# Two-layer graph network: the order of SyncE's two requests in the second layer

**Profiler page.** One profiled execution on the slowest core, in us unless ns is written; L12 is line 12 of the kernel. 1 busy time (PEld: TensorE's weight loads), 2 busy tenths in 40 slices (PEclk: granted clock), 3 DMA queues, 4 the chain that ended last, 5 costly groups with the idle time before them and its releaser, 6 DMA issues.

```text
span 3282.3 us, 80682 instructions
## 1 busy us (share of the span) xinstructions
PE 2522.7 (77%) x21341; PEld 1924.9 (59%) x21342; DVE 2581.4 (79%) x4954; ACT 2359.8 (72%) x5435; POOL 2255.3 (69%) x2290
## 2 busy tenths in 40 slices
PE   5777778777777777777777877488888888788887
PEld 3555555555555555555555555366666766666666
DVE  7999999999999999999999999755455545555555
ACT  4788878888878888787887888466565656666664
POOL 7677777777777777777777777456556556666663
PEclk9899999999999999999999999699898889999998
DMA  3222222222222222222222222233233333333332
GB/s 98 55 76 72 70 73 69 75 74 71 74 70 75 72 71 73 71 74 70 74 72 70 74 72 71 53 94 100 86 93 93 92 93 93 93 93 96 94 100 73
DMA packets 202600, 259.55 MB, mean 79 GB/s; under 512 B 113983, under 2 KB 176224, under 8 KB 202208
## 3 DMA queue, kind: packets, MB, share of 16 engines
q1 hardware_dynamic: 130434, 216.39, 18.9%
q0 software_dynamic: 72128, 42.69, 8.4%
HBM read 165.67 MB, written 93.22 MB: 79 GB/s over the span
## 4 chain that ended last, share of the span: by engine, by line
POOL 32%; issue 23%; DMA 15%; PE 14%; DVE 9%; ACT 4%; POOLq 1%; DVEq 1%; SPq 1%; ACTq 0%
POOL z_split L491 24%; DMA z_split<-table,idx 9%; POOL z_split L538 8%; DMA idx<-in_src_gathered 6%; PE last_bank L911 5%; DVE space_edges L1214 4%; PE banks L944 3%; ACT space_keys L607 3%; PE win_bank L763 3%; DVE space_edges L1207 2%; PE banks L854 2%; DVE space_edges L1199 1%; POOLq L516 1%; PE win_bank L929 1%; SPq L443 1%
## 5 line engine op out<-in xcount | busy, mean ns | idle before, releaser
L491 POOL DMA_INDIRECT z_split<-table,idx x1568 | 1513.1, 965 | 509.1 <-issue 471.3
L538 POOL DMA_INDIRECT z_split<-table,idx x686 | 699.3, 1019 | 443.1 <-DMA idx<-in_src_gathered 235.0
L854 PE MATMUL banks<-w_sb,space_edges 128*128 128x256 f32 x3136 | 774.2, 391 | 137.5 <-DVE space_edges L1214 132.2
L854 PEld LDWEIGHTS banks<-w_sb,space_edges 128*128 128x128 f32 x3136 | 592.2, 195 | 287.8 <-ACT space_edges L584 97.4
L763 PE MATMUL win_bank<-onehot,space_keys 128*32 128x128 f32 x3136 | 408.4, 287 | 352.0 <-issue 336.3
L763 PEld LDWEIGHTS win_bank<-onehot,space_keys 128*32 128x32 f32 x3136 | 343.3, 115 | 429.5 <-issue 420.8
L714 ACT ACTIVATE space_edges<-banks 128x1188 bf16<-128x1188 f32 x297 | 344.0, 1160 | 294.8 <-PE banks L944 282.4
L607 ACT ACTIVATE space_keys<-z_split,sh 128x24 f32<-128x24 f32 x1568 | 342.7, 301 | 254.5 <-DMA z_split<-table,idx 254.5
L592 ACT ACTIVATE space_edges<-neg_iota,neg_loc 128x128 f32<-128x128 f32 x1568 | 477.6, 395 | 0.7 <-DVE fallback_rows L1108 0.7
L944 PE MATMUL banks<-space_keys,is_part 128*128 128x396 bf16 x1782 | 431.6, 354 | 32.4 <-DVE space_keys L1445 22.4
L714 ACT ACTIVATE space_nodes<-banks 128x1188 bf16<-128x1188 f32 x297 | 343.9, 1161 | 143.2 <-PE banks L944 127.5
(11 more groups left out here) (141 smaller groups left out, 3003.6 us busy)
## 6 DMA issues: line engine op xcount, KB each, us to landing
pre_table<-space_nodes SPq DMA_DIRECT2D x96, 891.0 KB
space_edges<-pre_table SPq DMA_DIRECT2D x48, 891.0 KB
space_nodes<-pre_table SPq DMA_DIRECT2D x48, 891.0 KB, 4.5
z_split<-table,idx POOLq DMA_INDIRECT x2254
space_keys<-in_edge_t SPq DMA_DIRECT2D x196, 128.0 KB
idx<-in_src SPq DMA_DIRECT2D x196, 4.0 KB
sh<-in_sh SPq DMA_DIRECT2D x196, 16.0 KB
table<-h_split SPq DMA_DIRECT2D x5, 384.0 KB, 2.3
```

Of the source, the lines that this page charges most:

```text
L491: pool.indirect_dma_start(out=z[j][:, t, :], out_offset=None, in_=table_dram, in_offset=bass.IndirectOffsetOnAxis(ap=idx[j][:, t:t + 1], a ...
L538: pool.indirect_dma_start(out=z_split[u][:, t, :], out_offset=None, in_=table_2, in_offset=bass.IndirectOffsetOnAxis(ap=idx[u][:, t:t + 1] ...
L854: mm = pe.matmul(w_ps[q][:, t, :], hid[q][:, t * P:(t + 1) * P], w2_sb[:, :], start=True, stop=True)
```

**Old kernel.**

| what | value |
|---|---|
| time, median of 3 runs | 3283.82 us (3282.05 to 3290.01) |
| time of the profiled execution | 3284.03 us |
| its span | 3282.3 us |
| TensorE matmul busy | 2522.7 us, 77% |
| VectorE busy | 2581.4 us, 79% |
| ScalarE busy | 2359.8 us, 72% |
| GpSimd busy | 2255.3 us, 69% |
| mean granted TensorE clock | 0.944 |
| share of GpSimd in the chain that ended last | 32% |
| share of DMA in that chain | 15% |

**Task.**

```python
h = jnp.maximum(_layernorm(x), 0.0)
neigh = jax.ops.segment_sum(h[src], dst, num_segments=12500)
x = x + (1.0 + eps) * h + neigh
```

**Modification.** In the loop over pairs, SyncE asked for the list of pair i and then, after a wait for the sums, for the stored counts of pair i. Now it asks for the list of pair i+1 before it waits for the sums that free the buffer for the counts of pair i. The list of pair 2 is asked for ahead of the loop, and the last two pairs stand behind it. The waits and the transfers themselves are the same.

```diff
-            with sp.Fori(1, PAIRS // 2) as n:
+            def idx_in(i, u, gathers):
+                sp.wait_ge(s_z[1][u], 16 * GATHERED * gathers)
+                sp.dma_start(idx[u][:, 0:GATHERED], src_gathered[i, :, :]).then_inc(s_idx[1][u], 16)
+
+            def pre_in(i, u):
+                sp.wait_ge(s_counted, i - 1)
+                sp.dma_start(counts[u][:, 0:PRE, :, :].rearrange("p t s n -> p (t s n)"),
+                             pre_table[i, :, :]).then_inc(s_pre_in[u], 16)
+
+            idx_in(2, 0, 1)
             sp.wait_ge(s_pre_out, 16 * (PAIRS - FIRST_PRE))
+            with sp.Fori(1, PAIRS // 2 - 1) as n:
                 for u in range(2):
-                    sp.wait_ge(s_z[1][u], 16 * GATHERED * n)
-                    sp.dma_start(idx[u][:, 0:GATHERED], src_gathered[2 * n + u, :, :]).then_inc(s_idx[1][u], 16)
-                    sp.wait_ge(s_counted, 2 * n + u - 1)
-                    sp.dma_start(counts[u][:, 0:PRE, :, :].rearrange("p t s n -> p (t s n)"),
-                                 pre_table[2 * n + u, :, :]).then_inc(s_pre_in[u], 16)
+                    idx_in(2 * n + u + 1, 1 - u, n + u)
+                    pre_in(2 * n + u, u)
+            idx_in(PAIRS - 1, 1, PAIRS // 2 - 1)
+            for i in range(PAIRS - 2, PAIRS):
+                pre_in(i, i % 2)
```

**Estimate beforehand.** The prediction took a second-layer loop through late list requests as the limit, then GpSimd's pace: from 11.71 us a pair to 9.3 to 9.4 us, about 2.35 us on 95 pairs, 223 us gained, giving 3061 us, between 3040 and 3110.

**After the run.** Run time went down by 6.4%.

The changed kernel takes 3084.31 us, the median of 4 runs (3053.89 to 3090.61); the kernel before took 3286.91 us (3282.05 to 3294.28, 4 runs beside it). The ratio over all of these runs is 0.9363, with a 95% interval of 0.9298 to 0.9429: 6.4% faster (the medians alone give 0.9384). The changed kernel's own runs differ by 1.2%, more than those of before; its trace is that of the slowest of them, 3090.61 us.

What follows compares the result with a forecast made beforehand.

Steps and rivals of the forecast that it cites:

- The cause: Second layer: GpSimd's gathers wait for index lists requested late behind the wait for sums, 235.0 us over the layer.
- the 4.6 us that it read from request to gather: SyncE's list request at 2641.24 to GpSimd's first gather at 2645.82, taken as the list's landing time before the change.
- nine microseconds to land in: Second layer: the list requested early, in mid-trip, would have about a whole gather, nine microseconds, in which to land.
- The new limit: Second layer after the change: GpSimd's work and remaining gaps set each pair, 9.26 us; TensorE needs less, 8.8 us.
- GpSimd's pace: Second layer: 699.3 us of gathers plus 208.1 us of other gaps, 907.4 us over 98 pairs, 9.26 us each.
- the danger that the prediction feared: Second-layer gathers: earlier requests and denser loads slow them by 2.6 us a pair, ending at 3300 us; slower: chance 0.02.
- the prediction's smaller gain: Second layer: TensorE's trips stay nearer 10 us for a lower clock, about 3120 us; no separate chance given.
- a lower clock for TensorE: Second layer: the reason given for trips staying nearer 10 us and a smaller gain, about 3120 us.

**Why the prediction was right, and where its terms were off.**

The prediction was 3061 us, between 3040 and 3110 us; the kernel takes 3084.31 us.

- **The cause: right.** Before, GpSimd stood still for 235.0 us of the second layer because the list for its next gather was asked for late and then stood in the queue. After the change these waits are 3.0 us, a pair takes 9.62 us in place of 11.71 us, and the layer is 197.0 us shorter. This is the main cause of the measured gain. It has two parts, which a kernel told apart that asked for the list behind the same wait, but ahead of the 891 KB of stored counts: the list then landed in 1.6 us in place of 3.8 us, and the kernel took 3169.26 us against 3291.26 us beside it, a ratio of 0.9636. The full change has 0.9363. So, taken in this order, the place in the queue gave more than half of the gain, and not waiting for the sums the rest. The prediction credited the wait alone; the 4.6 us that it read from request to gather were in good part time behind the load. And it gave the early list nine microseconds to land in, where the rows show 7.85 and 5.5 us; both were enough.

- **The new limit: right in kind.** It named GpSimd's pace as what would be left. After the change 658 of the 664 gathers from 2134 us on start 0.30 us behind the end of the one ahead, so GpSimd has next to no slack; and with six gathers in place of seven (a tile's sums left out) the changed kernel took 3012.46 us, a pair 8.83 us, and TensorE no longer waited for rows. So GpSimd sets the pace with seven, and TensorE's 8.8 us are the next limit.

- **GpSimd's pace: the mis-sized term.** The prediction took 907.4 us, 9.26 us a pair, and allowed 9.3 to 9.4 us; the page after gives 715.4 + 233.2 = 948.6 us, 9.68 us a pair, and the period is 9.62 us. Of the missing 41.2 us, 25.1 us are idle time. A gap of 0.30 us stands ahead of every gather, and it is contained in each of the 81 waits for lists that the prediction struck out whole: 81 x 0.30 = 24.3 us come back. The other 16.1 us are longer gathers, 1043 ns in the mean against 1019 ns. Slower gathers from denser traffic were the danger that the prediction feared, at 2.6 us a pair; what came is 0.16 us a pair. That the traffic is its reason is not shown: with six gathers the layer moved more, 117 to 124 GB/s against 109 to 119 GB/s, and the gathers took 1026 ns.

- **The rows behind the load: a step that was missed.** Every second trip after the change is still some 10.1 us long, as the prediction's smaller gain had it, but at a clock of 1.00: TensorE waits for rows, 62.6 us in 48 waits. Where the load was asked for just before the last gather ended, the rows took some 4.5 us to arrive, and 2.0 us where it had been asked for long before. The same delay accounts for most of what the kernel with the list ahead of the load, but behind the old wait, fell short of the full gain: there the rows took 4.05 us in the median, in a loop over two pairs of some 20.7 us. GpSimd's pace hides it after the full change. The cause is read from the times and was not tested by itself.

- **The clock: another step that was missed.** The prediction feared a lower clock for TensorE and knew no gain from it. It went the other way, to 0.98 to 1.00 from 0.86 to 0.95. Before, 39 of 95 trips ran in part at half clock, behind stalls of 1.88 to 5.54 us. Behind one of 3.08 us the rest of the trip took 7.77 us in place of 4.83 us, the next request for a list stood behind that, and the stall came again. With the lists left late and TensorE kept at work by 1.3 us of products without use, the clock was 0.97 to 1.00 and the kernel took 3218.44 us against 3291.26 us, a ratio of 0.9788. So the half clock was in all likelihood a link of the loop; the products also moved the load against the gathers, and the two were not separated. The forecast did not need the clock, since it went from 11.71 us straight to the pace of the next limit.

The Trainium skill, in "TensorE: Matmul & The Clock Gate", section "Loop structure matters more than you think", says that whether matmuls run at the full clock is decided by the loop nest, and shows as the bad form a loop with a long wait for a DMA ahead of its product. The trace agrees: behind waits for rows 39 of 95 trips lost the full clock before, and one of 94 after the requests had changed places.

What stays open: six gaps of 2.0 to 4.7 us in GpSimd's gathers, 22.8 us in all after the change, which the trace puts down to nothing; why the gathers became longer; and why the four runs of the changed kernel spread over 1.2%.

**What to carry to other kernels.**

In an in-order queue, look for the small request that a late engine needs and that stands behind a wait or a large transfer which it has no use for: here 3.5 KB behind 891 KB, and both the wait and the queue had to go for the full gain. Price such a change by the pace of the next limit and not by the wait that is removed, and leave in the fixed gap that stands ahead of each instruction, here 0.30 us ahead of a gather, since a wait in the trace contains it. Look also at what a large load meets: here rows that were fetched while it ran arrived some 2 us later. Where a stall drops TensorE's clock, the slow work behind it can be part of what makes the next stall.

**What the runs showed of the hardware.**

- A stall of TensorE of 3.08 us was followed by a granted clock of 0.50 over the next 4 us, one of 2.36 us by 0.58; behind one of 1.12 us the clock stayed at 1.00. In 39 of 95 trips it fell behind stalls of 1.88 to 5.54 us, while other stalls of up to 3.00 us left it at 1.00.
- Adding 1.3 us of TensorE work a trip made the kernel some 2% faster: the waits for rows fell from 176.4 to 62.6 us, and the clock was 0.97 to 1.00.
- A list of 3.5 KB took 3.8 us to land when it was asked for behind the load of 891 KB, and 1.6 us ahead of it.
- In the kernels before and after, where TensorE waited for them, gathered rows arrived 1.9 to 2.4 us after the end of the last gather when the load had been asked for over 3.8 us before that end, and 3.9 to 4.9 us after it when it had been asked for less than 1.6 us before.
- After the change, 658 of the 664 gathers that GpSimd starts from 2134 us on come 0.30 us after the end of the one ahead.
